# Self attention scores from two-part float32r operands, one 64-row tile per half, both max halves ahead of both score halves

### Which function is being tuned?

```python
q = split_heads(holo_linear(x, basis_q, phase_q, amp_q))
k = split_heads(holo_linear(x, basis_k, phase_k, amp_k))
v = split_heads(holo_linear(x, basis_v, phase_v, amp_v))
attn = jnp.einsum('bhqd,bhkd->bhqk', q, k) * scale
attn = jax.nn.softmax(attn, axis=-1)
out = jnp.einsum('bhqk,bhkd->bhqd', attn, v)
```

### Which lines change?

q and k are written as two float32 parts (a rounded fp32r half and the rest), with one subtraction on VectorE in place of two subtractions and a cast, and with two stores a job in place of three or four. In the attention a half of a tile is one fp32r product over 48 rows (the max) or 50 rows (the score with its two maximum rows), so a step has four products in place of six, and both max halves are issued ahead of both score halves. In place of two rows of ones in each half of the key stack, 32 rows of each half are set to one, in all four ring places, ahead of the loads, and the loads wait for that.

```diff
         tmp = sb("cos_tmp", [96, 2, D], F32)
         ps = psum("ps_split", [P, NB, CH], F32)
         ps_res = psum("ps_res", [P, 2, CH], F32)
...
-            for which, dram, scale, order in ((0, G.q_dram, DH ** -0.5, (1, 0, 2)), (1, G.k_dram, 1.0, (2, 0, 1, 0))):
+            for which, dram, scale, order in ((0, G.q_dram, DH ** -0.5, (0, 1)), (1, G.k_dram, 1.0, (1, 0))):
...
-                                    None, [(0, CH, view, t) for t, view in head_views(dram, order, c, blk)]))
+                                    None, head_views(dram, c, blk, order)))
...
-                split_products(pe, jobs, ps, made, read, 4 * c, 4 * c + 4)
+                for j in range(4 * c, 4 * c + 4):
+                    if j >= NB:
+                        pe.wait_ge(read, 2 * (j - NB + 1))
+                    (lhsT, rhs), = jobs[j].products
+                    pe.matmul(ps[:, j % NB, :], lhsT, rhs, start=True, stop=True).then_inc(made, 1)
...
-            split_rest(dve, jobs, full, parts, read, rest, split)
+            for j in range(len(jobs)):
+                dve.wait_ge(read, 2 * j + 2)
+                dve.tensor_tensor(halves[:, j % NB, 1, :], full[:, j % NB, :], halves[:, j % NB, 0, :].bitcast(F32),
+                                  ALU.subtract).then_inc(split, 1)
...
-                split_read(act, jobs, ps, full, parts, made, read, split, stored, 4 * c, 4 * c + 4)
+                for j in range(4 * c, 4 * c + 4):
+                    act.wait_ge(made, j + 1)
+                    if j >= NB:
+                        act.wait_ge(split, j - NB + 1)
+                        act.wait_ge(stored[j % NB], 32 * (j // NB))
+                    for out in (full[:, j % NB, :], halves[:, j % NB, 0, :]):
+                        act.activation(out, ps[:, j % NB, :], ACT.Identity, bias=0.0, scale=jobs[j].scale).then_inc(read, 1)
...
-            split_store(sp, jobs, parts, split, stored)
+            for j, job in enumerate(jobs):
+                sp.wait_ge(split, j + 1)
+                for part, dst in job.stores:
+                    sp.dma_start(dst, halves[:, j % NB, part, :].bitcast(F32)).then_inc(stored[j % NB], 16)
+            for r in range(NB):
+                sp.wait_ge(stored[r], 32 * len(jobs[r::NB]))
...
-STACK_A, STACK_B = 4 * DH, 2 * DH + 2
-ROW_B = 2 * DH
+STACK = 3 * DH + 2
+ROW_MAX = 3 * DH
...
-def load_pairs(sp, n, G, q_a, k_a, ready):
-
-    r = n.ring()
-    for block in range(4):
-        rows = slice(2 * DH * block, 2 * DH * (block + 1))
-        first = 2 * DH if block % 2 == 0 else DH
-        sp.dma_start(q_a[rows, r, :], G.q_dram[n.times(1), 0:2 * DH]).then_inc(ready[r], 16)
-        sp.dma_start(k_a[rows, r, :], G.k_dram[n.times(1), first:first + 2 * DH]).then_inc(ready[r], 16)
-
-
-def load_rest(sp, n, G, q_b, k_b, ready):
+def load_stacks(sp, n, G, q, k, ready):
 
     r = n.ring()
     for half in range(2):
-        rows, cols = slice(64 * half, 64 * half + 2 * DH), slice(half * CH, (half + 1) * CH)
-        sp.dma_start(k_b[rows, r, :], G.k_dram[n.times(1), 0:2 * DH]).then_inc(ready[r], 16)
-        sp.dma_start(q_b[rows, r, cols], G.q_dram[n.times(1), DH:3 * DH, cols]).then_inc(ready[r], 16)
-
-
-PAIR_LOADS, REST_LOADS = 8, 4
+        for stack, dram, again in ((q, G.q_dram, 0), (k, G.k_dram, DH)):
+            row = 64 * half
+            sp.dma_start(stack[row:row + 2 * DH, r, :], dram[n.times(1)]).then_inc(ready[r], 16)
+            sp.dma_start(stack[row + 2 * DH:row + ROW_MAX, r, :], dram[n.times(1), again:again + DH]).then_inc(ready[r], 16)
+
+
+STACK_LOADS = 8
...
-        q_a, k_a = sb("q_pairs", [P, 4, S], BF16), sb("k_pairs", [P, 4, S], BF16)
-        q_b, k_b = sb("q_rest", [P, 4, S], BF16), sb("k_rest", [P, 4, S], BF16)
+        q, k = sb("q_stack", [P, 4, S], F32), sb("k_stack", [P, 4, S], F32)
...
-        max_parts = sb("max_parts", [P, 4, 2, TPB], BF16)
-        max_rows = sb("max_rows", [2 * TPB, 4, P], BF16)
-        ident_b = sb("ident_b", [P, P], BF16)
+        max_parts = sb("max_parts", [P, 4, 2, TPB], F32R)
+        max_rows = sb("max_rows", [2 * TPB, 4, P], F32)
...
-                        row, first = 64 * half + ROW_B + part, TPB * part + NKT // 2 * half
-                        sp.dma_start(q_b[row:row + 1, r, half * CH:(half + 1) * CH],
+                        row, first = 64 * half + ROW_MAX + part, TPB * part + NKT // 2 * half
+                        sp.dma_start(q[row:row + 1, r, half * CH:(half + 1) * CH],
...
+            sp.wait_ge(rows_set, 2)
             for n in range(3):
                 load(Slot(0, n))
...
-            def tile(half, stack, rows):
-                return stack[64 * half:64 * half + rows]
-
-            def keys(stack, n, a, z):
-                return stack[:, n.ring(), a:z]
+            def tile(half, stack, n, rows, a, z):
+                return stack[64 * half:64 * half + rows, n.ring(), a:z].bitcast(F32R)
 
             def max_ready(n, m):
                 if m == 0:
-                    pe.wait_ge(pairs_in[n.ring()], n.turn(16 * PAIR_LOADS, 16 * PAIR_LOADS))
+                    pe.wait_ge(ready[n.ring()], n.turn(16 * STACK_LOADS, 16 * STACK_LOADS))
                 wait(pe, max_done, pos(n, (NKT, m - 1)))
 
             def max_half(n, m, h):
-                return pe.matmul(pm[:, m % 2, h * CH:(h + 1) * CH], tile(h, keys(q_a, n, m * P, (m + 1) * P), STACK_A),
-                                 tile(h, keys(k_a, n, h * CH, (h + 1) * CH), STACK_A), start=True, stop=True)
-
-            def pairs(s, t, h):
-                pe.matmul(ring[:, bank(f"S{t}{h}"), :], tile(h, keys(k_a, s, t * P, (t + 1) * P), STACK_A),
-                          tile(h, keys(q_a, s, h * CH, (h + 1) * CH), STACK_A), start=True, stop=False)
-
-            def remainder(s, t, h):
-                pe.matmul(ring[:, bank(f"S{t}{h}"), :], tile(h, keys(k_b, s, t * P, (t + 1) * P), STACK_B),
-                          tile(h, keys(q_b, s, h * CH, (h + 1) * CH), STACK_B),
-                          start=False, stop=True).then_inc(score_made, 1)
+                pe.matmul(pm[:, m % 2, h * CH:(h + 1) * CH], tile(h, q, n, ROW_MAX, m * P, (m + 1) * P),
+                          tile(h, k, n, ROW_MAX, h * CH, (h + 1) * CH), start=True, stop=True).then_inc(max_made, 1)
+
+            def score_half(s, t, h):
+                wait_bank(pe, s, f"S{t}{h}")
+                pe.matmul(ring[:, bank(f"S{t}{h}"), :], tile(h, k, s, STACK, t * P, (t + 1) * P),
+                          tile(h, q, s, STACK, h * CH, (h + 1) * CH), start=True, stop=True).then_inc(score_made, 1)
 
             def scores(s, t):
 
                 more = ahead_of(s, t)
                 if t == 0:
-                    pe.wait_ge(rest_in[s.ring()], s.turn(16 * REST_LOADS, 16 * REST_LOADS))
                     pe.wait_ge(rows_in[s.ring()], s.turn(64, 64))
-                wait_bank(pe, s, f"S{t}0")
-                pairs(s, t, 0)
                 if more:
                     max_ready(*more)
-                    max_half(*more, 1).then_inc(max_made, 1)
-                remainder(s, t, 0)
-                wait_bank(pe, s, f"S{t}1")
-                pairs(s, t, 1)
-                if more:
-                    max_half(*more, 0).then_inc(max_made, 1)
-                remainder(s, t, 1)
+                    max_half(*more, 0)
+                    max_half(*more, 1)
+                score_half(s, t, 0)
+                score_half(s, t, 1)
...
-                pe.transpose(ring[0:2 * TPB, bank("MAX"), 0:P // 2].bitcast(BF16), max_parts[:, n.ring()].rearrange("p a t -> p (a t)"),
-                             ident_b[:]).then_inc(max_turned, 1)
+                pe.transpose(ring[0:2 * TPB, bank("MAX"), 0:P],
+                             max_parts[:, n.ring()].rearrange("p a t -> p (a t)").bitcast(F32), G.ident[:]).then_inc(max_turned, 1)
...
-                row = 64 * half + ROW_B
-                dve.memset(k_b[row:row + 2, :, :].bitcast(F32), ONES).then_inc(rows_set, 1)
+                row = 64 * half + 2 * DH
+                dve.memset(k[row:row + 2 * DH, :, :], 1.0).then_inc(rows_set, 1)
...
-        self.q_dram = dram("q_parts", [SLOTS, 3 * DH, S], BF16)
-        self.k_dram = dram("k_parts", [SLOTS, 4 * DH, S], BF16)
+        self.q_dram = dram("q_parts", [SLOTS, 2 * DH, S], F32)
+        self.k_dram = dram("k_parts", [SLOTS, 2 * DH, S], F32)
```

More of the change, by code:

```diff
@@ L169, in split_read @@
             act.wait_ge(split, j - NB + 1)
-            act.wait_ge(stored[j % NB], 16 * sum(len(one.stores) for one in jobs[j % NB:j:NB]))
+            act.wait_ge(stored[j % NB], 16 * len(job.stores) * (j // NB))
         c = job.cols
@@ L195, in split_store @@
         sp.wait_ge(split, j + 1)
-        for a, b, dst, *part in job.stores:
-            sp.dma_start(dst, parts[:, j % NB, part[0] if part else slice(0, 3), a:b]).then_inc(stored[j % NB], 16)
+        for a, b, dst in job.stores:
+            sp.dma_start(dst, parts[:, j % NB, :, a:b]).then_inc(stored[j % NB], 16)
     for r in range(NB):
```

(27 more changed lines are left out.)

### What did one profiled run look like?

How to read it: one execution, slowest core, us unless ns; L and a number is a source line. 1 busy time by engine, 2 the same in 40 slices (tenths; PEclk the granted TensorE clock), 3 DMA queues, 4 the chain that set the end, 5 groups by cost and what they waited for, 6 DMA issues and landing times. The chain is left out here.

```text
span 1628.9 us, 27125 instructions
## 1 busy us (share of the span) xinstructions
PE 1306.4 (80%) x8413; PEld 737.7 (45%) x8413; DVE 1052.4 (65%) x2078; ACT 885.6 (54%) x1547; POOL 221.1 (14%) x386
## 2 busy tenths in 40 slices
PE   5589999999987277699989999979425668874885
PEld 1222333333234033578878788854114333343663
DVE  4588888888826276543356666626988557744547
ACT  3357777777765166475666757526512336543232
POOL 0000000000000011020020202023660100022400
PEclk9579999999997699799999999989767769986897
DMA  8522222222102321132233434300000431104001
GB/s 289 150 59 58 62 63 60 64 62 63 54 1 61 99 73 36 39 104 93 89 119 127 155 123 160 123 8 1 0 0 1 112 69 54 46 14 146 7 1 65
DMA packets 84763, 118.52 MB, mean 73 GB/s; under 512 B 24777, under 2 KB 53834, under 8 KB 84178
## 3 DMA queue, kind: packets, MB, share of 16 engines
q1 hardware_dynamic: 84306, 116.58, 23.0%
q0 software_dynamic: 384, 1.05, 0.2%
HBM read 98.01 MB, written 19.30 MB: 72 GB/s over the span
## 5 line engine op out<-in xcount | busy, mean ns | idle before, releaser
L761 DVE TENSOR_REDUCE a_neg_max<-a_ps_max 128x1 f32<-128x1024 f32 x256 | 312.2, 1223 | 47.1 <-PE a_ps_max L626 31.8
L718 ACT ACTIVATE AT<-a_ps_ring 128x512 f32<-128x512 f32 x512 | 277.9, 595 | 84.8 <-PE a_ps_ring L634 83.4
L1652 PE MATMUL f_ps_h<-f_h_hi,f_w_hi 128*128 128x512 f32 x640 | 252.4, 394 | 9.5 <-DVE f_w_lo L1643 4.4
L1652 PE MATMUL f_ps_h<-f_h_lo,f_w_hi 128*128 128x512 f32 x640 | 251.1, 392 | 0.0
L626 PE MATMUL a_ps_max<-a_k_pairs,a_q_pairs 64*128 64x512 bf16 x512 | 191.4, 396 | 15.7 <-DMA a_k_pairs<-k_parts 9.5
L669 PE MATMUL a_ps_out<-AT,a_values 128*32 128x256 f32 x2048 | 164.5, 393 | 4.8 <-ACT a_out_raw L735 3.9
L630 PE MATMUL a_ps_ring<-a_q_pairs,a_k_pairs 64*128 64x512 bf16 x512 | 164.2, 385 | 1.3 <-DMA a_q_rest<-a_max_rows 0.8
L634 PE MATMUL a_ps_ring<-a_q_rest,a_k_rest 34*128 34x512 bf16 x512 | 161.9, 381 | 0.0
L1643 DVE TENSOR_TENSOR f_w_lo<-w_raw,f_w_hi 128x1024 fp32r<-128x1024 f32 (+1 forms) x96 | 111.7, 1165 | 52.9 <-ACT f_w_hi L1638 52.8
L1652 PEld LDWEIGHTS f_ps_h<-f_h_hi,f_w_hi 128*128 128x128 f32 x640 | 121.4, 190 | 39.0 <-DVE f_w_lo L1643 4.8
L1652 PEld LDWEIGHTS f_ps_h<-f_h_lo,f_w_hi 128*128 128x128 f32 x640 | 121.3, 189 | 25.1
(11 more groups left out here) (342 smaller groups left out, 2378.3 us busy)
## 6 DMA issues: line engine op xcount, KB each, us to landing
w_raw<-in_ffn_units SPq DMA_DIRECT2D x80, 512.0 KB, 3.2
a_q_pairs<-q_parts SPq DMA_DIRECT2D x128, 64.0 KB, 1.8
a_k_pairs<-k_parts SPq DMA_DIRECT2D x128, 64.0 KB, 1.8
qx_parts<-p_split_parts SPq DMA_DIRECT2D x32, 192.0 KB, 2.4
k_parts<-ps_split_parts SPq DMA_DIRECT2D x32, 128.0 KB, 2.4
a_k_rest<-k_parts SPq DMA_DIRECT2D x64, 64.0 KB, 1.8
w_raw<-in_ffn_w SPq DMA_DIRECT2D x16, 256.0 KB, 2.6
wmat<-in_wmat SPq DMA_DIRECT2D x1, 3584.0 KB, 15.1
```

Of the source, the lines that this page charges most:

```text
L718: act.activation(probs[:, t % EB, h * CH:(h + 1) * CH], ring[:, bank(f"S{t}{h}"), :], ACT.Exp).then_inc(exp_done, 1)
L761: dve.tensor_reduce(neg_max[:, n.ring(), m:m + 1], pm[:, m % 2, :], AX_X, ALU.max, negate=True).then_inc(max_done, 1)
L1652: mm = pe.matmul(out, w[:, slot, wcols], x, start=(first and n == 0), stop=(last and n == len(pairs) - 1))
```

### How long did it take before?

| | us | count |
|---|---|---|
| median of three runs | 1629.65 | |
| profiled execution, its own time | 1630.63 | |
| its span in the trace | 1628.9 | |
| whole span, TensorE busy | 1306.4 (80%) | 8413 |
| whole span, VectorE busy | 1052.4 (65%) | 2078 |
| whole span, ScalarE busy | 885.6 (54%) | 1547 |
| VectorE row maxima (L761), mean 1223 ns, busy / idle before | 312.2 / 47.1 | 256 |
| ScalarE exponentials (L718), mean 595 ns, busy / idle before | 277.9 / 84.8 | 512 |
| TensorE max halves (L626), bf16, mean 396 ns | 191.4 | 512 |
| TensorE score pairs (L630), bf16, mean 385 ns | 164.2 | 512 |
| TensorE score remainders (L634), bf16, mean 381 ns | 161.9 | 512 |
| TensorE values product (L669), mean 393 ns | 164.5 | 2048 |
| weight load of the bf16 score pairs (L630), mean 93 ns | 37.5 | 512 |
| weight load of an fp32r product of the feed-forward stage (L1652), mean 190 ns | 121.4 | 640 |
| 200 to 300 us: TensorE / VectorE / ScalarE busy, granted clock 1.00 | 97.81 / 87.23 / 78.96 | |
| 30 to 60 us: granted clock 0.57, DMA share 0.73, 204 GB/s | | |

### Faster or slower?

The kernel now needs 5.6% more time.

The changed kernel took 1722.87 us (median of four runs, 1711.68 to 1751.31). Against the kernel before, 1629.51 us beside it, the ratio is 1.0557 with a 95% interval of 1.0472 to 1.0642: slower by 5.6%, where 1622 us was forecast. Each ratio in this document leaves out the runs over 1.5% above the shortest of their kernel, here the one of 1751.31 us. The profile after is that of the shortest run, 11 us under the median.

A forecast was written before the change was run, and what follows sets the result against it. The prediction took TensorE to pace the attention step narrowly before, and VectorE to bind at 1.29 us after. It summed 1629.65 - 10 (attention) - 6 (projection) + 8 (ones) to about 1622 us, range 1602 to 1643.

The forecast's parts named there:

- TensorE paces a step before, and four products make it shorter than VectorE's 1.29 us: Self attention step: TensorE falls from 1.33 us to about 1.15 to 1.25 us, so VectorE binds at 1.29 us.
- Once a slot the queue issues four rows of maxima and then eight loads; a faster step exposes them; about 10 us are left as gain: Self attention: 0.04 us gained in each of 256 steps, about 10 us, with the queue's issue exposed by faster steps.
- The projection, with fewer stores: minus 6 us: Projection: eight stores a chunk for fourteen and less VectorE work, but more bytes, give back perhaps 6 us over four chunks.
- Setting 32 rows to one ahead of the loads: plus 7 to 8 us: Before the attention's first loads: two memsets take 7 us and the loads wait for them, costing about 7 to 8 us.
- the 2 us forecast: Ahead of the scores: the projection's minus 6 us and the plus 8 us for setting the ones, taken together.
- The strongest way to the slow side: fp32r tiles don't overlap, 1670 us: Attention: products or weight loads in two 64-row tiles don't overlap, step 1.48 us, time near 1670 us; chance of slower 0.25.

### Why was the prediction wrong?

The forecast was 1622 us, and the kernel took 1722.87. The main cause of the loss is TensorE's clock: in the attention it averaged 0.78 in place of 0.99, since in 20 of the 32 slots (a slot is one score matrix, worked in eight steps) TensorE stood still for operands that landed late, and its clock fell fifteen times to 1.2 GHz, for 3 to 41 us each, where a step takes 2.17 us in place of 1.28. With the loads issued ahead of the rows of maxima, and nothing else changed, the clock was 0.99 and the time 1621.67 us. With the loads as late as in the changed kernel but the wait filled with products, the clock was 0.99 too (1667.62 us, the price of the filling).

- **TensorE paces a step before, and four products make it shorter than VectorE's 1.29 us.** Right. Two fp32r products in two 64-row tiles take 0.50 us together, and a step at the full clock fell from 1.33 to 1.28 us, VectorE's pace.
- **Once a slot the queue issues four rows of maxima and then eight loads; a faster step exposes them; about 10 us are left as gain.** This is the step that failed. The exposed wait was named but given no price of its own, and what it does to the clock was put at nothing: the sum took the clock of 1.00 in the profile before for granted. The loads also grew: 128 KB in 32 rows land 2.9 to 3.0 us after the issue, the 64 KB of before after 1.8. The waits between slots came to 25.2 us in place of 3.6, and the falls of the clock behind them cost about 78 us more (191 us at the half clock, times 0.41). The score stretch adds up from these: 359.6 us with the loads ahead, plus 25 and 78, is 463 us, and 458.6 were measured. How much of the wait the later landing brings and how much the shorter step, no run separates.
- **How long the clock stays down.** The kernel before with four bf16 products a step (its 64-row score product left out) waited longer for its loads, 32.4 us, and took 1623.91 us: its clock fell behind the waits nearly as often, fourteen times, but for 3 to 7 us each, 51 us in all against 191. Coming out of the half clock at the start of the scores, too, the bf16 kernels are at the full clock by 100 us and the fp32r ones from 102 us on, the one with six fp32r products at 112 us. So waits as long don't cost 5% by themselves; the slow return of the clock in the fp32r kernels makes them do so. The kernels differ in operand type, in rows (64 and 34 against 48 and 50) and in the length of the weight loads. The order of a step is out, since the changed kernel with score half and max half in turn, as before, lost the clock as well (1735.37 us), and so, by the start of the scores, are the count of products and the order of the loads. A weight load of fp32r takes 0.18 us at the full clock and about 0.3 at the half, against 0.09 for bf16, and lies partly open behind each values product. That this keeps the array from getting its clock back is a guess that no run tests.
- **The projection, with fewer stores: minus 6 us.** It gave more: the first of the two memsets that follow it starts at 63.41 us in place of 71.84, 8.4 us earlier.
- **Setting 32 rows to one ahead of the loads: plus 7 to 8 us.** Right. Two memsets of 3.47 us now stand ahead of the loads, 7.9 us from the start of the first memset to the first load. The two terms cancel: the first load is issued at 71.29 us, before at 71.36. That the scores begin 1.5 us later (94.2 us in place of 92.7), near the 2 us forecast, is luck: it comes from a term that the sum hadn't, the larger loads, behind which the first max product starts 1.1 us later (77.68 us against 76.57).
- **The strongest way to the slow side: fp32r tiles don't overlap, 1670 us.** The side was right and the mechanism wrong. They overlap (0.50 us for two). Six fp32r products, each score product issued twice, did make a step of 1.50 us at the full clock, against 1.33 for six of bf16, but the change has four.
- **Could the change have gained with its loads in time?** The 10 us look near, with 14 us less in the score stretch (373.7 to 359.6), but that is luck. The same order of the loads gives the kernel before 9.6 of them (364.1 us), and 0.75% of the time (ratio 0.9925), as much as both together (0.9954, intervals overlapping). The gain belongs to the loads; to the four products 4.5 us of the score stretch are left, by one trace of each, and no gain in the time that the runs can measure.

The Trainium skill, in "TensorE: Matmul & The Clock Gate", section "HAM oscillation — how this bites in real kernels", describes a kernel whose TensorE falls back to the slow clock in each DMA wait and starts each next group of products cold. This case agrees in part: the clock goes from 1.00 to 0.50 right behind a wait of 1.19 us that follows other idle time, 1.44 us of work in 3, but not behind each wait (15 falls for 20 waits), and not behind the five waits of up to 0.9 us in the kernel before or the 22 of up to 0.9 us with six fp32r products.

### What carries over to other kernels?

A wait of one engine is priced at its own length only as long as TensorE's clock survives it; when a change shortens the steps, look at what each step waits for once a turn, and count the steps behind it that run at the half clock as a rival with a price of its own (here 78 us behind 25 us of waits). Ask of each transfer in the queue whether it stands behind something that it doesn't need: eight loads (twelve in the kernel before) issued ahead of four rows were worth 0.75% to the kernel before and 100 us to the changed one. When operands get wider, read the landing time of the new size from a like row before taking over the old one.

### What did the runs show of the hardware?

- TensorE at 1.2 GHz can show as busy all the time and yet not get 2.4 GHz back, in the changed kernel for 40 us on end. Busy time in this profile is thus no sign that the clock will rise. The windows row:

```profile
256.00:296.00 40.00, 40.00 (x221) 12.94 (x220) 22.39 (x24) 20.94 (x43) 1.27 (x4) 0.50 0.18 40
```

- The loads of the score products' weights from 120 us on, after (to 500 us) and then before (to 440 us) (min/median/max in ns, first and last start, form):

```profile
L634 PEld LDWEIGHTS a_ps_ring<-a_q_stack,a_k_stack x412: 182/187/335, 120.2 to 499.1; 50*128 50x128 f32 x138
```

```profile
L630 PEld LDWEIGHTS a_ps_ring<-a_q_pairs,a_k_pairs x436: 92/93/96, 121.0 to 439.6; 64*128 64x128 bf16 x146
```

  A weight load of 48 or 50 rows of fp32r takes 0.18 us, as long as one of 128 rows (0.19 us) and twice that of 64 rows of bf16 (0.093 us). The Trainium skill, in "TensorE: Matmul & The Clock Gate", section "Step-by-step: what each phase is for", says that the time of a weight load goes with its columns and not with its rows; these runs agree, all having 128 columns, and show that the operand type counts as well.
- The operands of a slot in fewer, larger transfers (768 KB in eight against 704 KB in twelve) didn't come sooner: 128 KB in 32 rows of 4 KB landed in 2.9 to 3.0 us, and so did the 64 KB in 16 rows of 4 KB that were issued between them (2.9 us), against 1.8 us for 64 KB in 32 rows of 2 KB in the kernel before. Whether the length of a row or the size of the transfers around it makes the difference, no run separates.
